# Mixing features in two 64-partition streams, with another order of work in a step

## The edit

- A gathered tile holds two streams of 64 rows. Partitions 0 to 63 carry the first 8 samples of each bank, partitions 64 to 127 the other 8. A stream's tile spans parts of up to four samples (`BLK` 4 instead of 6), and the mixing of a bank is made of pairs of 64-row products, each into a PSUM bank of its own.
- Step order on TensorE: turn, mixing (lag 2, before 3), projection (lag 1), pairs (lag 4, before 5). Before: projection, mixing, turn, pairs.
- y is scaled a step after it was shifted, squared and summed; this was so before as well, but it now stands ahead of the scaling of u, and all lags are smaller.
- ps_u has one buffer instead of two, and its halves are shared with the turned gathers and the turned pairs; ps_y has two buffers of two banks.
- The loop over rounds is unrolled; z is turned and packed in two parts; of the last two rounds' tails, the third round's first multiplication (`top1`) stands after the loop, ahead of the last turn of pairs, and its second behind the last interaction layer.

The first `step` below is TensorE's, the second VectorE's.

```diff
-PATTERN_B = PATTERN * 128 // NF
-BLK = 6
+HALF = 64
+BLK = 4
-W_LAG = 3
-Z_LAG = 5
+MIX = 2
+SCALE = MIX + 1
+PAIR = SCALE + 1
-        ps_u = ps("ps_u", [128, 2, 2, 512 // E, E])
-        ps_y = [ps(f"ps_y{i}", [128, BANK_B, P]) for i in range(2)]
+        ps_u = ps("ps_u", [128, 2, GT, E])
+        ps_y = ps("ps_y", [128, 2, 2, 512])
...
+            def project(g):
+
+                pe.wait_ge(emb_copied, g + 1)
+                wait(pe, u_scaled, g)
...
-                for n, (tile, tt, lo, hi, b0, b1) in enumerate(parts):
-                    mm = nc.tensor.matmul(flat[:, lo:hi], u_norm[:, tile, :], wsi[:, tt, b0:b1, :],
-                                          start=(n == 0), stop=(n == len(parts) - 1), skip_group_check=True)
+                for n, (tile, tt, lo, hi, b0, b1) in enumerate(parts):
+                    for w in range(2):
+                        rows_of = slice(HALF * w, HALF * (w + 1))
+                        mm = nc.tensor.matmul(ps_y[:, g % 2, w, lo:hi], u_norm[rows_of, tile, :], wsi[rows_of, tt, b0:b1, :],
+                                              start=(n == 0), stop=(n == len(parts) - 1), skip_group_check=True)
...
+            def step(s):
+                if live(s):
+                    turn_gathers(s)
+                for r, chunks in due_of(s, TURN_PAIRS):
+                    pe.wait_ge(u_scaled, min(s - 1, STEPS))
+                    turn_pairs(r, chunks, ps_u[:, 1, 2:4, :].rearrange("p a b -> p (a b)"))
+                if live(s - MIX):
+                    mix_features(s - MIX)
+                if live(s - 1):
+                    project(s - 1)
+                if live(s - PAIR):
+                    pairs(s - PAIR)
+                for r, chunks in due_of(s, LAYER):
+                    if chunks[0] == 0:
+                        wait(pe, h2_ready, r)
+                    pe.wait_ge(zt_copied, len(TURN_PAIRS) * r + chunks[0] // 2 + 1)
+                    interaction_layer(r, chunks, ps_p[:, :])
+                if due(s, TURN_L):
+                    turn_layer(round_at(s, TURN_L), ps_p[:, :])
+                for r, chunks in due_of(s, TOP1):
+                    top1(r, chunks)
+                if due(s, TOP2):
+                    top2(round_at(s, TOP2))
...
+            for s in range(STEPS + PAIR):
+                step(s)
+
+
+            top1(LAST - 1, (0, 1, 2, 3))
+            turn_pairs(LAST, (0, 1, 2, 3), ps_y[:, 0, 0, :])
+            turn_pairs(LAST, (4,), ps_y[:, 0, 1, :])
+            for c in range(CHUNKS):
+                pe.wait_ge(zt_copied, len(TURN_PAIRS) * LAST + c // 4 + 1)
+                interaction_layer(LAST, (c,), ps_y[:, 1, 0, :])
+            top2(LAST - 1)
+            late_top1(DENSE_K)
+            turn_layer(LAST, ps_y[:, 0, 0, :])
+            pe.wait_ge(h2_ready, LAST)
+            output(0, BT * LAST)
+            late_top1(LAYER_K)
+            late_top2()
...
+            def step(s):
+                if due(s, STATS):
+                    stats_l(round_at(s, STATS), ps_p[:, :])
+                if live(s - MIX):
+                    shift_y(s - MIX)
+                if live(s - SCALE):
+                    invert_y(s - SCALE)
+                    scale_y(s - SCALE)
+                if live(s - 1):
+                    invert_u(s - 1)
+                    scale_u(s - 1)
+                if live(s - MIX):
+                    sum_y(s - MIX)
+                for n, lag in enumerate(TURN_Z):
+                    if due(s, lag):
+                        turn_z(round_at(s, lag), n)
+                        pack_z(round_at(s, lag), n)
...
```

More of the change, by code:

```diff
@@ L38 @@
 TOPK = (USED + DD) // 128
-W_LAG = 3
-Z_LAG = 5
[L44 to L50, removed]
+MIX = 2
+SCALE = MIX + 1
+PAIR = SCALE + 1
+STEPS = ROUNDS * GROUPS
+TURN_Z = PAIR + GROUPS, PAIR + GROUPS + 1
+TURN_PAIRS = {TURN_Z[1] + 1: (0, 1), TURN_Z[1] + 2: (2, 3), TURN_Z[1] + 3: (4,)}
+LAYER = {at + 1: chunks for at, chunks in TURN_PAIRS.items()}
+STATS = max(LAYER) + 1
+TURN_L = STATS + 1
+TOP1 = {TURN_L + 1: (0, 1), TURN_L + 2: (2, 3)}
+TOP2 = max(TOP1) + 1
+RELU2 = TOP2 + 1
+LAST = ROUNDS - 1
+Z_PACKS = (0, 1), (2, 3, 4)
 def group_tiles(q):
@@ L57, in bank_parts @@
 def bank_parts(m):
+    n = BANK_B // 2
     mm, base = m % (BANKS // 2), PATTERN * (m // (BANKS // 2))
     parts = []
[L62 to L65, removed]
+    for tt in range(n * NF * mm // HALF, (n * NF * (mm + 1) - 1) // HALF + 1):
+        first, last = HALF * tt // NF, (HALF * tt + HALF - 1) // NF
+        lo, hi = max(first, n * mm), min(last, n * mm + n - 1)
+        parts.append((base + tt, tt, P * (lo - n * mm), P * (hi + 1 - n * mm), lo - first, hi + 1 - first))
     return parts
@@ L200, in dlrm_tower, with live, round_at, due @@
             sem(n) for n in ("h1_mm", "h1_ready", "h2_mm", "h2_ready", "out_mm", "out_copied", "stored"))
[L202 to L212, removed]
         def wait(eng, s, n):
-            if not isinstance(n, int) or n > 0:
+            if n > 0:
                 eng.wait_ge(s, n)
[L219 to L240, removed]
+        def live(g):
+            return 0 <= g < STEPS
+        def round_at(s, lag):
+            r = (s - lag) // GROUPS
+            return r if (s - lag) % GROUPS == 0 and 0 <= r < LAST else None
+        def due(s, lag):
+            return round_at(s, lag) is not None
+        def due_of(s, table):
+            return [(round_at(s, lag), what) for lag, what in table.items() if due(s, lag)]
+        def z_pack_of(c):
+            return next(n for n, chunks in enumerate(Z_PACKS) if c in chunks)
         def z_copy_of(m):
@@ L249, in z_cols, with h1_bank, h2_bank, y_bank @@
             return slice(at, at + P + 1)
[L251 to L264, removed]
+        def h1_bank(c):
+            return (ps_u[:, 0, 0, :], ps_u[:, 1, 0, :], ps_y[:, 1, 1, 0:BT], ps_z[:, 0:BT])[c]
+        def h2_bank(c):
+            return ps_y[:, c, 1 - c, 0:BT]
+        def y_bank(g):
+            return ps_y[:, g % 2, :, 0:BANK_B // 2 * P]
         LAYER_K, DENSE_K = tuple(range(USED // 128)), tuple(range(USED // 128, TOPK))
[L267 to L272, removed]
         block = ctx.enter_context(nc.Block())
@@ L384, in project, with mix_features @@
                     for half in range(2):
                         rows_of = slice(D * half, D * (half + 1))
-                        mm = nc.tensor.matmul(ps_u[:, q % 2, half, i, :], emb_t[rows_of, q % 2, i, :], ws_c[rows_of, :],
+                        mm = nc.tensor.matmul(ps_u[:, half, i, :], emb_t[rows_of, g % 2, i, :], ws_c[rows_of, :],
                                               start=True, stop=True)
                 mm.then_inc(u_mm, 1)
[L390 to L395, removed]
+            def mix_features(g):
+                pe.wait_ge(u_scaled, g + 1)
+                wait(pe, y_shifted, g - 1)
+                parts = bank_parts(g % BANKS)
@@ L480, in late_top1, with late_top2 @@
                         mm.then_inc(late_h1_mm, 1)
[L482 to L490, removed]
+            def late_top2():
+                for k in range(H1 // 128):
+                    pe.wait_ge(late_h1_ready, k + 1)
@@ new lines, in square_u, with root_u @@
+            def square_u(g):
+                act.wait_ge(u_mm, g + 1)
+                for k in range(len(group_tiles(g % GROUPS))):
+                    a = nc.scalar.activation(u_sq[:, g % 2, k, :], ps_u[:, k % 2, k // 2, :], ACT.Square,
+                                             accum_out=u_var[:, g % 2, k:k + 1])
+                a.then_inc(u_squared, 1)
+            def root_u(g):
+                n = len(group_tiles(g % GROUPS))
+                act.wait_ge(u_squared, g + 1)
+                wait(act, u_inv, g - 1)
+                nc.scalar.activation(u_std[:, g % 2, 0:n], u_var[:, g % 2, 0:n], ACT.Sqrt, bias=eps[:, :],
+                                     scale=1.0 / E).then_inc(u_root, 1)
@@ L765, in _ @@
-            run(act, step)
-            relu1_late(1)
+            def step(s):
+                if live(s):
+                    copy_gathers(s)
+                for r, chunks in due_of(s, TURN_PAIRS):
+                    act.wait_ge(u_mm, min(s, STEPS))
+                    copy_pairs(r, chunks[0] // 2, chunks, ps_u[:, 1, 2:4, :].rearrange("p a b -> p (a b)"))
+                if due(s, TOP2):
+                    relu1(round_at(s, TOP2))
+                if due(s, RELU2):
+                    relu2(round_at(s, RELU2))
+                if live(s - 1):
+                    square_u(s - 1)
+                    root_u(s - 1)
+                if due(s, STATS):
+                    root_l(round_at(s, STATS))
+                if live(s - MIX):
+                    square_y(s - MIX)
+                if s % GROUPS == PAIR - 1 and live(s):
+                    place_x(s // GROUPS)
+                if live(s - PAIR) and (s - PAIR) % BANKS in Z_LAST:
+                    copy_z(s - PAIR)
+                if due(s, TURN_L):
+                    scale_l(round_at(s, TURN_L), ps_p[:, :])
```

(47 more changed lines are left out.)

524 lines of the change are left out of this document (191 added, 333 removed).

## The program it belongs to

```python
x = layer_norm(dense_t @ Wd.T, gd, bd)                        # 512 x 128
y = layer_norm(jnp.einsum('bnd,ed->bne', e, Ws), gs, bs)      # 512 x 26 x 128
y = jnp.einsum('bne,pn->bep', y, Wsi)                         # 512 x 128 x 32
y = layer_norm(y, gsi, bsi)
T = jnp.concatenate([x[:, None, :], jnp.swapaxes(y, 1, 2)], axis=1)   # 512 x 33 x 128
Z = jnp.einsum('bnd,bmd->bnm', T, T)
z = layer_norm(Z[:, TRIL_I, TRIL_J] @ Wl.T, gl, bl)[:, :384]  # 528 -> 512, 384 used
h = jnp.concatenate([z, dense_t], axis=1)
h = jnp.maximum(h @ W_top1 + b_top1, 0.0)                     # 640 -> 512
h = jnp.maximum(h @ W_top2 + b_top2, 0.0)                     # 512 -> 256
out = h @ W_top3                                              # 512 x 1
```

## Baseline

| | |
|---|---|
| time, median of 3 runs | 182.4 us (181.58 to 182.67) |
| the profiled execution's own time | 183.37 us |
| its span | 181.6 us |
| TensorE busy, matmuls | 156.6 us, 86% |
| TensorE busy, weight loads | 120.1 us, 66% |
| VectorE busy | 118.1 us, 65% |
| ScalarE busy | 98.0 us, 54% |
| GpSimd busy (gathers) | 101.0 us, 56% |
| chain that ended last, by engine | PE 36%, POOL 23%, DVE 16%, issue 14%, ACT 7% |

### Its profile

One profiled execution on the slowest core, in us unless ns is written; L12 is line 12 of the kernel. 1 busy time (PEld: TensorE's weight loads), 2 busy tenths in 40 slices (PEclk: granted clock), 3 DMA queues, 4 the chain that ended last, 5 costly groups with the idle time before them and its releaser, 6 DMA issues.

```text
span 181.6 us, 5111 instructions
## 1 busy us (share of the span) xinstructions
PE 156.6 (86%) x1888; PEld 120.1 (66%) x1888; DVE 118.1 (65%) x300; ACT 98.0 (54%) x413; POOL 101.0 (56%) x108
## 2 busy tenths in 40 slices
PE   0288979799796887999999989999998999789894
PEld 0275865468584665656899864779986658585573
DVE  2818645588796599249874996696499669860300
ACT  3005634568674648157947675486677643623052
POOL 1777777777777777777777777777770000000000
PEclk9999999999997897599999999999999999999999
DMA  3531716341111111111111111111010000000000
GB/s 95 187 86 30 289 52 219 125 144 27 31 28 26 32 24 29 25 31 30 24 33 25 31 29 25 29 22 28 23 29 7 0 0 5 0 0 4 0 0 0
DMA packets 5295, 8.27 MB, mean 46 GB/s; under 512 B 2400, under 2 KB 3100, under 8 KB 5021
## 3 DMA queue, kind: packets, MB, share of 16 engines
q0 software_dynamic: 3328, 3.41, 8.2%
q1 hardware_dynamic: 1949, 4.62, 7.6%
HBM read 8.03 MB, written 0.00 MB: 44 GB/s over the span
## 4 chain that ended last, share of the span: by engine, by line
PE 36%; POOL 23%; DVE 16%; issue 14%; ACT 7%; DMA 2%; DVEq 0%; ACTq 0%; SPq 0%
POOL emb L313 23%; PE ps_p L432 11%; PE ps_y L397 7%; PE ps_p L450 5%; DVE z L897 4%; PE ps_u L386 3%; DVE y_var L879 3%; ACT u_sq L628 2%; DVE y L872 2%; PE ps_z L410 2%; PE ps_u L476 2%; PE ps_y L492 1%; DVE rows L889 1%; DMA emb<-tbl,idx 1%; DMA idx_base<-base 1%
## 5 line engine op out<-in xcount | busy, mean ns | idle before, releaser
L313 POOL DMA_INDIRECT emb<-tbl,idx x104 | 100.8, 969 | 35.0 <-issue 31.4
L397 PE MATMUL ps_y<-wsi,u_norm 128*128 128x192 f32 (+4 forms) x256 | 47.3, 332 | 0.0
L397 PEld LDWEIGHTS ps_y<-wsi,u_norm 128*128 128x128 f32 x256 | 41.9, 206 | 5.2 <-issue 2.1
L872 DVE SCALAR_TENSOR_TENSOR y<-ps_y,vec,shift 128x512 f32<-128x512 f32 x32 | 23.9, 746 | 22.0 <-PE ps_y L397 22.0
L628 ACT ACTIVATE u_sq<-ps_u 128x128 f32<-128x128 f32 x104 | 27.3, 279 | 11.8 <-PE ps_u L386 11.7
L621 ACT COPY emb_t<-ps_u 128x256 f32<-128x256 f32 (+1 forms) x32 | 10.5, 328 | 32.8 <-PE ps_u L376 32.7
L642 ACT ACTIVATE y_sq<-y 128x512 f32<-128x512 f32 x32 | 20.0, 624 | 9.1 <-DVE y L872 9.1
L386 PE MATMUL ps_u<-ws_c,emb_t 64*128 64x128 f32 x208 | 23.8, 337 | 0.9 <-ACT emb_t L621 0.5
L386 PEld LDWEIGHTS ps_u<-ws_c,emb_t 64*128 64x128 f32 x208 | 17.1, 214 | 9.6 <-issue 5.6
L879 DVE TENSOR_REDUCE y_var<-y_sq 128x16 f32<-128x512 f32 x32 | 21.7, 678 | 0.8 <-ACT y_sq L642 0.8
L432 PE MATMUL ps_p<-wl,z_t 128*128 128x512 f32 x40 | 21.7, 656 | 0.4 <-ACT z_t L675 0.4
(11 more groups left out here) (87 smaller groups left out, 168.3 us busy)
## 6 DMA issues: line engine op xcount, KB each, us to landing
emb<-tbl,idx POOLq DMA_INDIRECT x104, 2.4
wl<-wl_chunks SPq DMA_DIRECT2D x1, 1280.0 KB, 5.4
w_top<-w SPq DMA_DIRECT2D x1, 1280.0 KB, 5.7
dense<-dense_t SPq DMA_DIRECT2D x1, 512.0 KB, 3.8
w_top<-w SPq DMA_DIRECT2D x1, 512.0 KB
pick<-picks SPq DMA_DIRECT2D x1, 255.0 KB, 2.8
wsi_raw<-wsi_rows SPq DMA_DIRECT2D x1, 208.0 KB, 2.5
wd<-wd_t SPq DMA_DIRECT2D x1, 128.0 KB, 2.7
```

Source lines behind the costliest of these rows:

```text
L313: pool.indirect_dma_start(emb[:, k, :], None, tbl, bass.IndirectOffsetOnAxis(ap=idx[:, g:g + 1], axis=0),).then_inc(gathered[q], 16)
L397: mm = nc.tensor.matmul(flat[:, lo:hi], u_norm[:, tile, :], wsi[:, tt, b0:b1, :], start=(n == 0), stop=(n == len(parts) - 1), skip_group_c ...
L872: nc.vector.scalar_tensor_tensor(y[:, m % 2, :, :], ps_y[m % 2][:, :, :], col("gs"), shift[:, :].unsqueeze(1).broadcast_to([128, BANK_B, P ...
```

## Expected

Gathers were to set the pace at 4.14 us a step, the loop staying under at 4.0. From 182.4, less 3.5 in the drain, plus 1.5 for the third round's second multiplication: 180.4; shorter waits make it 180 us, range 175 to 186.

## Measured

Change in run time: +21.0%.

The changed kernel takes 222.25 us (median of 4 runs, 219.84 to 224.87) against 182.35 us: a ratio of 1.2095, 95% interval 1.2013 to 1.2177. The forecast was 180 us, range 175 to 186.

What follows compares the result with a forecast made beforehand.

Steps and rivals of the forecast that it cites:

- The ring: Projection, root, scaling of u and mixing, closed by one ps_u buffer: 4.4 us with four tiles, about 3.3 with two, 4.0 average.
- projection to root: Part of the loop from TensorE's projection of a group to the root of u: 2.24 us, from 134.19 to 136.43.
- scaling: Part of the loop in which u is scaled: 0.63 us.
- handoffs: Part of the loop for passing work between engines: an estimated 0.2 us.
- the gathers' 4.14: Gathers run back to back, 1.27 us each, 4.14 us for a step of 3.25 tiles on average, untouched by the change.
- The other side: Mixing takes 1.7 us or another handoff enters: steps 4.4 us over 20 steps, end near 186; slower by over 1%, 0.28.
- The mixing: Twice as many products of half the rows on TensorE: about the old time, or 0.1 us less; 1.36 in the loop.
- The drain: The 46 us after the last gather: 3.5 us gained at the last interaction layer, about 1.5 lost behind it.
- the last pairs: In the drain the last bank's pairs come one step sooner, a gain of about 4 to 5 us from 158.65.
- the last layer: The last interaction layer starts near 161.5 us rather than 164.98, a gain of 3.5.

## Review

### Why the prediction was wrong

The forecast was 180 us; the kernel took 222.25 against 182.35. The main cause is the new ring that TensorE, ScalarE and VectorE close in every step because u has one PSUM buffer, and that the new order of their work makes long: the turn, the mixing and the projection of a step all wait for the scaling of the u of the step before. With a second buffer of u (y gave up one for it), the projection first, the turns last and ScalarE's copies behind the squares again, and all lags, streams and the drain as changed, the kernel took 186.28 us. With one buffer of u, but three orders turned round (projection ahead of mixing, u first on VectorE, the root of y a step later on ScalarE), it took 193.73. With the wait that one buffer brings put into the kernel before, where the ring also takes in the copy of the turned gathers, it took 243.9.

- *The ring was seen and mis-sized.* The prediction summed projection to root 2.24, scaling 0.63, mixing 1.36 and handoffs 0.2, on average 4.0 us a step, and concluded "That is just under the gathers' 4.14", so that the gathers would go on setting the pace. This is the step that failed. The sum left out the turns, which had gone into the ring ahead of the mixing (0.24 to 0.34 us of gathers, and 0.2 more in the steps that also turn pairs), and ScalarE's copy of the turned gathers, which now stands ahead of the squares of u and puts them off by 0.16 to 0.27 us. The mixing was taken too long (0.94 us measured), which hid part of this. Measured at full clock, a step that projects two tiles takes 3.81 us and one that projects four 4.62, or 4.83 where it turns two products of gathers, so (3 x 3.81 + 3 x 4.62 + 2 x 4.83) / 8 = 4.37 us, above the gathers' pace. Moving the turns and the copies behind them out of the ring, the turns into banks of their own, brought the kernel to 196.32 us.
- *Other work got into the ring.* The prediction's loop holds nothing of the interaction layer and the perceptron. With the clock held near full by filler products, the mean step was still 4.73 us, 203.74 us in all. The first multiplication went into TensorE's rests at no cost: the steps with it took 4.84 and 4.61 us, as without. But ScalarE took the perceptron's activations and the copies of the turned pairs ahead of the squares of u, so inside the ring, and a step with two tiles and four such activations took 5.74 us instead of 3.81. The kernel before took 180.82 on the same chip, so some 23 us are the ring, what stands in it, and the drain.
- *The clock was taken for granted.* The prediction had no term for it. Most steps without other work for TensorE left TensorE at rest for 0.7 to 2.4 us, and the granted clock stood at 0.50 for stretches of three and of six fortieths of the span (16 and 33 us), in which a step took 5.2 to 6.4 us and more. The filler products raised the mean clock from 0.796 to 0.958 and gave back 18.5 us (222.25 - 203.74), though they are extra work. So of the 1.17 us by which the mean step stood above the gathers' pace (5.31 against 4.14), the ring alone is 0.23, other work in it at most 0.36, and the clock at least 0.58.
- *The other side was named, and too small.* The strongest way to a slower kernel was "a handoff more enters the loop, so that a step takes 4.4 us"; it ended near 186 because it counted 0.26 us in 20 steps. The steps took 5.31.
- *The mixing was right in kind.* Eight 64-row products (sixteen records, which the prediction counts as products) take 0.94 us to the start of what follows, four of 128 rows took 1.20; forecast was the same time or 0.1 us less. At the end this is worth little: with two buffers of u, the 64-row form took 186.28 us and the 128-row form 187.37. What the streams take instead is PSUM: each stream writes a bank of its own, y's two buffers grew from two banks to four, and u gave up two. The Trainium skill, "TensorEngine Tiling (Array Packing)", section "Gotcha 1: PSUM Pressure", says that row tiles write to different PSUM banks and so press on PSUM; this kernel agrees, with y's four banks instead of two. With the banks taken from u and the new order it took 222.25 us, with them taken from y and the old order on TensorE 186.28.
- *The drain: a gain claimed, a loss found.* The prediction saw the last pairs 4 to 5 us earlier and the last layer 3.5 us earlier. From the last turn to the end the kernel took 43.6 us where it had taken 37.1: the last pairs came 14.6 us behind the turn (before, 14.2), so no sooner, and the end 29.0 us behind the pairs (before, 23.0). The third round's first multiplication (7.2 us, the first 4.4 of them at a granted clock of 0.50) stands ahead of the turn of pairs that lie ready 5.5 us earlier, and ScalarE takes the last root of the layer only behind another activation. Splitting that multiplication around the turn and moving the root, in the kernel with two buffers, brought 186.28 to 183.93 us.
- *There was more than one ring.* Turning round projection and mixing alone gave 208.53 us where 185 to 195 was expected: VectorE scaled u behind the shift of y, which waits for the mixing. With u first on VectorE too it was 211.79: ScalarE took the root of y, which waits for the sum of the same step, ahead of the next squares of u. Putting that root a step later as well gave 193.73 us. Only then was a single buffer of u nearly bearable: the last turn came 3.4 us later than before the change, in place of 29.9. That y is scaled a step after its shift had been so before; what was new is that its root is not taken a step later.

What stays open: the new order of TensorE with two buffers of u was not tried, so buffer and order are shown to do it together, and what the order would cost without the ring is not shown; in the single-buffer kernel with all three orders turned round, ring and clock were not told apart; and the pairs of 64-row products in one PSUM bank, which would have kept both buffers of u, were not tried. With everything opened (two buffers of u, the other drain, filler, u ahead of y's scaling, the later root) the new structure took 180.92 us, ratio 0.999 (0.995 to 1.0031): it is not better than the old one; its mean step, 4.20 us, leaves little above the gathers' 4.14.

### What to carry to other kernels

When a change takes a PSUM buffer away, write out the ring that it closes through every engine's queue, with each instruction that stands between the two ends in program order, and compare it with the pace of what feeds the kernel. Count what every engine does between the two ends in some steps only, too: here products in TensorE's rests cost nothing, but activations ahead of the squares on ScalarE made a step of 3.81 us one of 5.74. Look at the order of all three engines before you mend one: opening the ring on TensorE alone moved it to VectorE, and then to ScalarE. And price rests of TensorE at the lower clock: filler products in the rests show how much of a loss, at least, is the clock.

### What the runs showed of the hardware

- Rests of at most 2.4 us, in steps in which TensorE was 67 to 70% busy, were found both with a clock of 1.00 (42 to 59 us) and of 0.50 (65 to 88 us). So neither number tells the level in these rows. In the profiled execution of the same kernel with filler (94% busy) the clock was 1.00 for 117 us.
- Extra products in the rests made the changed kernel 18.5 us faster and the kernel before no faster (181.5 us, 1.0002): the same remedy paid only in the kernel whose end hung on TensorE's clock.
- Two streams of 64-row products side by side (eight products, sixteen records) take 0.94 us for a bank at full clock, against 1.20 for the 128-row form (four products). A stream's products are together 352 columns wide, the 128-row ones 608, so by columns alone an estimate is 1.20 x 352 / 608 = 0.70 us: about half of what could be had.
